# One-hots for five windows by two-tensor comparisons, with tiles that cover 7, 9 or 5 destinations

**Trace summary.** How to read it: one execution, slowest core, us unless ns; L and a number is a source line. 1 busy time by engine, 2 the same in 40 slices (tenths; PEclk the granted TensorE clock), 3 DMA queues, 4 the chain that set the end, 5 groups by cost and what they waited for, 6 DMA issues and landing times. The chain is left out here.

```text
span 4716.5 us, 86665 instructions
## 1 busy us (share of the span) xinstructions
PE 3592.1 (76%) x22511; PEld 2376.8 (50%) x22512; DVE 2991.8 (63%) x9870; ACT 1545.2 (33%) x4049; POOL 3462.8 (73%) x3374
## 2 busy tenths in 40 slices
PE   5478888749999899999973766676666666766674
PEld 3223333324444545445432666666666666666664
DVE  8999999831131312213133788878888888888887
ACT  0089999830010100001011333333333333333331
POOL 2178888877777777777777777777777777777772
PEclk8899999969999999999986999999999999999998
DMA  9424434589999899999963444444444444444442
GB/s 374 157 87 167 163 144 144 154 229 351 330 306 354 280 353 325 319 353 300 354 224 100 130 132 131 131 132 131 131 132 131 131 131 132 131 131 132 131 131 71
DMA packets 361978, 928.00 MB, mean 197 GB/s; under 512 B 75778, under 2 KB 193486, under 8 KB 360086
## 3 DMA queue, kind: packets, MB, share of 16 engines
q1 hardware_dynamic: 202230, 549.20, 34.2%
q0 software_dynamic: 143248, 319.88, 24.3%
q10 hardware_dynamic: 16400, 57.93, 3.2%
HBM read 726.32 MB, written 200.41 MB: 196 GB/s over the span
## 5 line engine op out<-in xcount | busy, mean ns | idle before, releaser
L940 POOL DMA_INDIRECT records<-recs,pos x1562 | 1733.7, 1110 | 472.8 <-issue 463.0
L1554 POOL DMA_INDIRECT kv<-kv_table,rec x1616 | 1550.6, 960 | 496.6 <-issue 474.9
L1101 PE MATMUL ps<-adj,mh 128*128 128x500 f16 (+1 forms) x6370 | 1313.8, 368 | 16.3 <-DVE ticks L1266 15.1
L1589 PE MATMUL ps<-msg,ohf 128*128 128x136 f32 x3232 | 494.0, 297 | 631.5 <-DVE msg L1652 631.3
L1101 PEld LDWEIGHTS ps<-adj,mh 128*128 128x128 f16 x6370 | 621.2, 98 | 688.1 <-issue 30.0
L1589 PEld LDWEIGHTS ps<-msg,ohf 128*128 128x128 f32 x3232 | 412.1, 194 | 706.6 <-DVE h L1666 352.6
L719 PE MATMUL ps<-h,deg 128*128 128x490 f16 x1875 | 493.0, 372 | 105.4 <-DVE h L621 87.0
L621 DVE TENSOR_SCALAR h<-deg,h 128x490 f16<-128x490 f16 x1875 | 546.4, 345 | 0.0
L1262 DVE TENSOR_TENSOR adj<-adj,quarter 128x128 f16<-128x128 f16 (+25 forms) x305 | 45.7, 208 | 764.2 <-DMA adj<-adj_full 736.4
L1619 ACT ACTIVATE msg<-scores 128x32 f32<-128x32 f32 x404 | 92.6, 229 | 1287.8 <-DVE scores L1647 1287.8
L1578 PE MATMUL ps<-qn,oht 128*128 x3232 | 440.6, 281 | 0.3 <-ACT at L1612 0.2
(11 more groups left out here) (255 smaller groups left out, 4182.4 us busy)
## 6 DMA issues: line engine op xcount, KB each, us to landing
adj<-adj_full SPq DMA_DIRECT2D x420, 875.0 KB, 5.9
adj_full<-blk SPq DMA_DIRECT2D x12, 6125.0 KB
records<-deg ACTq DMA_DIRECT2D x1, 56576.0 KB, 164.2
rec<-records SPq DMA_DIRECT2D x404, 136.0 KB
recs<-in_edge_attr POOLq DMA_DIRECT2D x71, 704.0 KB
kv<-kv_table,rec POOLq DMA_INDIRECT x1616
records<-recs,pos POOLq DMA_INDIRECT x1563
adj<-adj_tail SPq DMA_DIRECT2D x35, 437.5 KB, 3.7
```

What stands on the lines that cost most here:

```text
L940: G.indirect_dma_start(out=k.rec_d, out_offset=bass.IndirectOffsetOnAxis(ap=k.pos[:, at:at + 1], axis=0), in_=k.recs[:, q, j, :], in_offse ...
L1101: last = mm(bank, mh[:, part, hi, :], adj[:, c, x * width:(x + 1) * width], start=(hi == 0 and part == 0), stop=True, skip_group_check=True)
L1554: G.indirect_dma_start(out=kv[:, q, j, :], out_offset=None, in_=k.kv_d, in_offset=bass.IndirectOffsetOnAxis(ap=rec[:, q, j, RD:RD + 1].bit ...
L1589: last = mm(PS[:, 6 + q % S, j // 2 * MW:(j // 2 + 1) * MW], ohf[:, q, j, :], msg[:, q, j, :], start=(j % 2 == 0), stop=(j % 2 == 1))
```

**Starting point.**

- time, median of 3 runs: 4732.04 us (4731.92 to 4741.76)
- profiled execution: time, span: 4718.21 us, 4716.5 us
- adjacency stage (span time): about 250 to 925 us
- in 250 to 925: busy PE, DVE, ACT, POOL: 570.61, 673.49, 635.92, 569.65 us
- convolutions and projections: to about 2533 us
- first one-hot of the attention: 2594 us
- granted TensorE clock, 250 to 925: 0.99 of full speed

**Reference program.**

```python
src = concat([edge_index[0], loops]); dst = concat([edge_index[1], loops])
deg = segment_sum(ones, dst); norm = deg[src]**-0.5 * deg[dst]**-0.5
h = normalise(leaky(batchnorm(x @ W1 + b1)))
for _ in range(5):
    m = h @ W
    agg = segment_sum(m[src] * norm[:, None], dst) + bias     # = adjacency product
    h = leaky(batchnorm(agg))
# then: attention over the same edges with edge_attr_64, residuals, layernorms
```

**Change tried.** The values per edge are kept in fp16, each twice in a row. VectorE compares, for five windows in one instruction, two tensors: the row of numbers, repeated for each tile, and the pairs, repeated along the columns. Source tiles are counted in 50s for a destination instead of 49s. Tile 0 of a window covers destinations 0 to 6, tile 1 destinations 1 to 9, tile 2 destinations 5 to 9, so their one-hots and products have 350, 450 and 250 columns. ScalarE makes no one-hots. The preparation writes the pairs and counts the edges that the tiles cover; if any edge is not covered, the general path runs, as before. There are two buffers of five windows.

```diff
-WC = NB * WD
+HC = NB + 1
+WC = HC * WD
-LS = 10
-BY_ACT = (0, 1, 3)
+COVER = ((0, 7), (1, 10), (5, 10))
...
-                windows = k.wcode.rearrange("p (g j c) -> p j c g", j=WPP, c=WT)
                 for j in range(WPP):
                     v.wait_ge(turned, WPP + j + 1)
-                    V.tensor_copy(windows[:, j, :, :], PS[:, 4 + j % 4, 0:WT * WP].rearrange("p (c g) -> p c g", c=WT)).then_inc(taken, 1)
+                    V.tensor_copy(k.wcode[:, :, j, :, :].rearrange("p g c o -> p c g o"), twice(PS, j)).then_inc(taken, 1)
...
-            def windows(w0, xs):
-                for x in xs:
-                    w, q, lq = v.snap(w0 + x) if type(w0) is not int else w0 + x, x % SL, x % LS
-                    v.wait_ge(done, w + 1)
-                    for c in range(WT):
-                        if c == 0 or x % WPP not in BY_ACT:
-                            V.tensor_scalar(ohl[:, lq, c * P:(c + 1) * P], codes[:, 0:P], k.wlo[:, bass.ds(w * WT + c, 1)], None, ALU.is_equal)
-                    for c in range(WT):
-                        last = V.tensor_scalar(ohc[:, q, c, :], codes[:, :], k.wcode[:, bass.ds(w * WT + c, 1)], None, ALU.is_equal)
-                    last.then_inc(ready, 1)
+            def numbers(n, low, wide):
+                return codes[:, low:low + wide].rearrange("p (o c) -> p o c", o=1).broadcast_to([P, n, wide])
+
+            def spread(of, n, wide):
+                return of.rearrange("p (t x) o -> p t x o", x=1).broadcast_to([P, n, wide // 2, 2])
+
+            def pairwise(of, n):
+                return of.rearrange("p t (x o) -> p t x o", o=2)
+
+            def five(f, q):
+                if type(f) is not int or f > 0:
+                    v.wait_ge(done, f * WPP - WPP + SL)
+                own = bass.ds(f, 1)
+                n = WPP * WT
+                V.tensor_tensor(pairwise(ohl[:, q, :, :], n), pairwise(numbers(n, 0, P), n),
+                                spread(k.wlo[:, own, :, :, :].rearrange("p g j c o -> p (g j c) o"), n, P), ALU.is_equal)
+                for c, (least, end) in enumerate(COVER):
+                    wide = (end - least) * HC
+                    to = ohc[q][:, begin[c]:begin[c] + WPP * wide].rearrange("p (t x) -> p t x", t=WPP)
+                    last = V.tensor_tensor(pairwise(to, WPP), pairwise(numbers(WPP, least * HC, wide), WPP),
+                                           spread(k.wcode[:, own, :, c, :].rearrange("p g j o -> p (g j) o"), WPP, wide), ALU.is_equal)
+                last.then_inc(ready, 1)
...
-            def window(b, y, q, lq):
+            def window(b, y, q):
...
+                slot, x = y // WPP % 2, y % WPP
+                if x == 0:
+                    five = b * GB + y // WPP + 1
+                    pe.wait_ge(ready, pe.snap(five) if type(b) is not int else five)
                 pe.wait_ge(put, w + 1)
-                if y % WPP in BY_ACT:
-                    pe.wait_ge(ready_lo, (b * GB + y // WPP) * PAIRS + BY_ACT.index(y % WPP) + 1)
-                pe.wait_ge(ready, w + 1)
-                for c in range(WT):
-                    last = nc.tensor.matmul(PS[:, q, 0:WC], ohl[:, lq, c * P:(c + 1) * P], ohc[:, q, c, :], start=(c == 0), stop=(c == WT - 1))
+                for c, (least, end) in enumerate(COVER):
+                    wide = (end - least) * HC
+                    at = begin[c] + x * wide
+                    last = nc.tensor.matmul(PS[:, q, least * HC:end * HC], ohl[:, slot, x * WT + c, :], ohc[slot][:, at:at + wide],
+                                            start=(c == 0), stop=(c == WT - 1), skip_group_check=True)
                 last.then_inc(done, 1)
...
-            def distances(w, n):
-                for j in range(2):
-                    at = w * WT + 1 + j
-                    last = A.activation(away[:, n, j, :], codes[:, 0:P], ACT.Abs,
-                                        bias=k.wlo[:, bass.ds(at, 1)] if type(at) is not int else k.wlo[:, at:at + 1], scale=-1.0)
-                last.then_inc(away_ready, 1)
-
-            def onehots(lq, n, nth):
-                act.wait_ge(away_ready, nth + 1)
-                A.activation(ohl[:, lq, P:WT * P], away[:, n, :, :].rearrange("p j c -> p (j c)"), ACT.Relu, bias=1.0, scale=-1.0).then_inc(ready_lo, 1)
```

More of the change, by code:

```diff
@@ L44 @@
 NWT = NW * WT
-LS = 10
-BY_ACT = (0, 1, 3)
-PAIRS = len(BY_ACT)
+COVER = ((0, 7), (1, 10), (5, 10))
 AT_LO, AT_CODE = 4384, 0
@@ L134, in build @@
         k.thr = k.sb("thr", [P, WPP], FP32)
-        k.wlo, k.wcode = k.deg[:, AT_LO:AT_LO + NWT], k.h[:, AT_CODE:AT_CODE + NWT]
+        k.wlo, k.wcode = (of[:, at:at + NWT].bitcast(FP16).rearrange("p (g j c o) -> p g j c o", j=WPP, c=WT, o=2)
+                          for of, at in ((k.deg, AT_LO), (k.h, AT_CODE)))
         k.iota, k.identb = k.sb("iota_b", [P, P], BF16), k.sb("identb", [P, P], BF16)
@@ L222, in prepare @@
         below = sb("below", [P, WPP], FP32)
-        found = sb("found", [P, 4], FP32)
+        found = sb("found", [P, 12], FP32)
         allones = sb("allones", [P, 32], FP32)
@@ L261, in prepare, with twice @@
         full = E - TE
+        def twice(ps, j):
+            return ps[:, 4 + j % 4, 0:WT * WP].rearrange("p (c g o) -> p c g o", c=WT, o=1).broadcast_to([P, WT, WP, 2])
         with nc.Block() as block:
@@ L432, in _ @@
                 for j in range(WPP):
-                    last = V.tensor_scalar(codef[0:WP, j, :], codef[0:WP, j, :], k.thr[0:WP, j:j + 1], float(NB), ALU.subtract, ALU.mult)
+                    last = V.tensor_scalar(codef[0:WP, j, :], codef[0:WP, j, :], k.thr[0:WP, j:j + 1], float(HC), ALU.subtract, ALU.mult)
                 L(last)
-                for c, least in enumerate((-0.5, WC - 0.5)):
-                    last = V.tensor_scalar(flat(wsrc).bitcast(FP32), flat(codef), least, None, ALU.is_ge, ALU.add, accum_out=found[0:WP, c:c + 1])
-                    L(last)
@@ L438, in _ @@
-                V.tensor_tensor(found[0:WP, 2:3], found[0:WP, 0:1], found[0:WP, 1:2], ALU.subtract).then_inc(found_ready, 1)
+                tiles = lambda t, c: t[0:WP, :, c * P:(c + 1) * P]
+                for c, (least, end) in enumerate(COVER):
+                    for n, d in enumerate((least, end)):
+                        L(V.tensor_scalar(tiles(wsrc, c).bitcast(FP32), tiles(codef, c), d * HC - 0.5, None, ALU.is_ge, ALU.add,
+                                          accum_out=found[0:WP, 2 * c + n:2 * c + n + 1]))
@@ L439, in _ @@
+                ends_of = found[0:WP, 0:2 * WT].rearrange("p (c n) -> p n c", n=2)
+                L(V.tensor_tensor(found[0:WP, 6:6 + WT], ends_of[:, 0, :], ends_of[:, 1, :], ALU.subtract))
+                V.tensor_reduce(found[0:WP, 9:10], found[0:WP, 6:6 + WT], AX.X, ALU.add).then_inc(found_ready, 1)
                 V.tensor_tensor(flat(codef), flat(codef), flat(wdst).bitcast(FP32), ALU.add).then_inc(halves_made, 1)
-                windows = k.wcode.rearrange("p (g j c) -> p j c g", j=WPP, c=WT)
@@ L441, in _ @@
                 for j in range(WPP):
                     v.wait_ge(turned, WPP + j + 1)
-                    V.tensor_copy(windows[:, j, :, :], PS[:, 4 + j % 4, 0:WT * WP].rearrange("p (c g) -> p c g", c=WT)).then_inc(taken, 1)
+                    V.tensor_copy(k.wcode[:, :, j, :, :].rearrange("p g c o -> p c g o"), twice(PS, j)).then_inc(taken, 1)
                 v.wait_ge(found_summed, 1)
-                L(V.tensor_scalar(found[0:1, 3:4], PS[0:1, 3, 0:1], float(E), None, ALU.not_equal))
-                L(V.tensor_copy(k.gb[0:1, LEAD + NPR + 9:LEAD + NPR + 10], found[0:1, 3:4]))
+                L(V.tensor_scalar(found[0:1, 10:11], PS[0:1, 3, 0:1], float(E), None, ALU.not_equal))
@@ L448, in _ @@
+                L(V.tensor_copy(k.gb[0:1, LEAD + NPR + 9:LEAD + NPR + 10], found[0:1, 10:11]))
             @block.scalar
@@ L460, in _ @@
                                          accum_out=at[0:WP, 0, j:j + 1]).then_inc(heads_counted, 1)
-                windows = k.wlo.rearrange("p (g j c) -> p j c g", j=WPP, c=WT)
                 act.wait_ge(ge_summed, 1)
@@ L464, in _ @@
                     act.wait_ge(turned, j + 1)
-                    nc.scalar.activation(windows[:, j, :, :], PS[:, 4 + j % 4, 0:WT * WP].rearrange("p (c g) -> p c g", c=WT),
-                                         ACT.Copy).then_inc(taken, 1)
+                    nc.scalar.activation(k.wlo[:, :, j, :, :].rearrange("p g c o -> p c g o"), twice(PS, j), ACT.Copy).then_inc(taken, 1)
             @block.tensor
@@ L526, in _ @@
                 pe.wait_ge(found_ready, 1)
-                nc.tensor.matmul(PS[0:32, 3, 0:1], allones[0:WP, :], found[0:WP, 2:3], start=True, stop=True).then_inc(found_summed, 1)
+                nc.tensor.matmul(PS[0:32, 3, 0:1], allones[0:WP, :], found[0:WP, 9:10], start=True, stop=True).then_inc(found_summed, 1)
 def adjacency(k):
@@ L535, in adjacency @@
     PUT = 4
-    STEP, TAKEN = 20, 6
+    STEP, TAKEN = 4, 6
     GB = BW // WPP
@@ L551, in adjacency @@
```

(77 more changed lines are left out.)

**Outcome.** The kernel now needs 1.1% less time.

The changed kernel takes 4682.92 us (median of 4 runs, 4681.33 to 4683.98) against 4731.98 us: a ratio of 0.9891, 95% interval 0.9874 to 0.9909. That is 49 us faster, less than a third of the 165 us forecast. The time lies outside the range of the forecast (4515 to 4650 us). The profiled executions (4718.21 and 4683.98 us) differ by 34 us; the profiled one of before was the shortest of its kernel, so 15 of the 49 us lie in executions that no trace shows.

A forecast was written before the change was run, and what follows sets the result against it. Two chains were taken to bound the attention's start: VectorE's stage with the convolutions, and GpSimd's scatter. The scatter ending about 130 + 35 = 165 us earlier, attention unchanged, gave 4567 us, range 4515 to 4650 us.

The forecast's parts named there:

- 165 us forecast: End of GpSimd's scatter: about 130 us from the shorter adjacency stage plus 35 us from 25 more scatters, to 2430 us.
- VectorE was the limit of the stage: Adjacency stage, about 250 to 925 us: VectorE's wide comparisons set the pace, 1.09 us a window, 681 us for 625.
- five windows at 4.1 us on VectorE: Adjacency stage: four two-tensor comparisons of 7170 elements, 3.5 us plus 0.4 to 0.6 fixed cost, against 5.45 us.
- 4.4 with TensorE's share: Adjacency stage, five windows: TensorE comes close at 4.3 us, unevenly spread, so 4.4 us was taken.
- the stage at 550 us: Adjacency stage at 4.4 us for five windows: 550 us, about 130 us less.
- 0.484: VectorE's two-tensor operations: ns an element, from 160 to 220 ns between 4 and 128 fp16 elements.
- two chains: Before the attention: VectorE's stage with the convolutions, ending at 2405 us, and GpSimd's scatter, ending at 2430 us.
- the cost of a scatter beside the new comparisons: GpSimd in the adjacency stage: issue 1107 ns instead of 1598, a scatter about 1.5 us instead of 2.0.
- 365 in the stage: GpSimd in the adjacency stage: some 365 scatters in 550 us instead of 340 in 681 us.
- that row: Profile row of the kernel before: a scatter issue takes 1107 ns beside fp32 operations with two tensors from SBUF.

**Why the prediction was wrong.**

**The main cause.** The attention starts when GpSimd has scattered the last edge record. The kernel gained 49 us and not the 165 us forecast because an issue of that scatter got slower in the stage that got shorter, 1755 ns for 1598, where the forecast had it get faster, 1107 ns. Nearly every issue waits for the end of the VectorE operation that is running 0.13 us after it starts, when that operation reads two tensors from SBUF. The new comparisons are such operations, 0.80 to 1.33 us long and back to back, so an issue that takes 970 ns without a wait took 1755 ns on the mean. With the row of numbers read from PSUM instead, and nothing else of the stage changed, VectorE kept its pace, the issue took 969 ns and the kernel 4524.6 us, 158 us less than the changed one.

**Right: VectorE was the limit of the stage, and the new comparisons relieve it.** The forecast put five windows at 4.1 us on VectorE, 4.4 with TensorE's share, and the stage at 550 us. It took 515 us, 4.12 us for five windows, and VectorE waited only 10.4 us for TensorE between 300 and 700 us. The stage ended 160 us earlier, where 130 were forecast. The 4.1 us were in part luck: an element cost 0.525 ns and not 0.484, which makes 3.76 us of the 7170 elements, and the fixed cost was lower than the 0.4 to 0.6 us assumed (about 0.3 us, an estimate from the starts of successive groups of five windows, 4.04 us apart). The Trainium skill, "VectorE: DVE Perf Modes", section "What auto-detection actually checks", states that an operation with two tensors reaches at best the mode of two elements at once, and takes it if every tensor is 16-bit with steps of one; the 0.525 ns agree with it.

**Right: the time goes through the scatter, too.** The forecast named two chains, this stage with the convolutions and GpSimd's scatter, and that the later one starts the attention. The attention itself did not change: from its first one-hot to the end are 4716.5 - 2594.4 = 2122 us before and 4682.2 - 2560.7 = 2122 us after.

**Wrong: the cost of a scatter beside the new comparisons.** This is the step that failed. The forecast took 1107 ns for an issue, read from seven scatters beside fp32 operations on two SBUF tensors, and with it 1.5 us for a scatter and 365 in the stage. Measured were 1755 ns, 2.16 us for a scatter with its share of the fetches (400 us for 185), and 238 in the stage, where the kernel before had 334 in its longer one. The sum: the stage ends 160 us earlier, but 334 - 238 = 96 scatters are left over, at 1.35 us each outside the stage 130 us; 30 us remain, and the last scatter did start 34 us earlier (2552.4 for 2586.1 us), as much as the profiled executions differ. The convolutions' gain beyond that became a wait: VectorE idled 201.3 us for the records, 61.5 before.

**Why that row misled.** The seven scatters beside fp32 operations were no measure of how much other two-tensor operations slow GpSimd. The operations there were 0.704 us apart and the scatters 1.41 us, two operations exactly: scatter and VectorE had fallen into step, and 0.14 us was what was left to the next end. With other lengths the same wait is another number: comparisons of half the length gave 1168 ns, the full ones 1755 ns, the same number of elements in both.

**The rival explanation.** That the stage's load as a whole slows the scatter is excluded twice: with the row of numbers in PSUM the engines were as busy as in the changed kernel and an issue took 969 ns, and with each comparison cut in two, the same elements and still both tensors from SBUF, it took 1168 ns. The second also speaks against the mere amount that VectorE reads from SBUF, which was the same. The Trainium skill, "SBUF — State Buffer", section "SBUF: two separate sides", states that VectorE and GpSimd share one pair of ports, that whichever starts first has it for the whole instruction while the other is blocked, and that on VectorE's side this concerns operations in a mode that uses two ports and, against a GpSimd operation that reads SBUF, those with two SBUF inputs. The traces agree where it matters here: the lengths of 97% of the scatters in the changed stage follow from a wait for the end of the running operation, within 60 ns, and with one tensor in PSUM none of the 357 scatters of the stage took over 1.05 us. They show more in one place: with the halved comparisons one issue waited 50.5 us, through 95 such ends.

**What stays open.** In the kernel before, the one-tensor comparisons delayed an issue to 1598 ns although each was only 0.3 us long. The wait there does not follow the ends of single operations: 242 of the 257 issues that were held up by more than 0.1 us got in 0.06 to 0.12 us after the last 128-column comparison of a group ended and the 490-column ones began; ends between two comparisons of one width seldom let them in. Why, no run took apart. Nor is it known why a single issue waited 50.5 us beside the halved comparisons.

**What to carry to other kernels.**

A change that speeds one engine up can slow another that the result also waits for: before a faster form of an operation is counted, see which other engine waits for it, and how long one instruction of it is. Where GpSimd issues indirect DMAs beside VectorE, an operand that is read again and again may be put into PSUM: here that cost VectorE no time and took 158 us off the kernel, where comparisons of half the length took off 72. And a mean taken beside a regular stream of operations can be a beat of two rhythms; compare the two periods before the number is carried elsewhere.

**What the runs showed of the hardware that was not expected.**

- An indirect DMA issue of GpSimd took 0.97 us and paid up to the whole rest of VectorE's running two-tensor operation on top, up to 0.98 us beside operations of 0.80 to 1.33 us.
- Reading one of the two tensors from PSUM changed the length of VectorE's fp16 comparisons by under 1% (1325 to 1320 ns for 2250 elements) and removed the wait (1755 to 969 ns an issue).
- A single issue can starve: one scatter took 51.49 us beside back-to-back VectorE operations of 0.41 to 0.86 us, until VectorE paused for 31 ns (seen once).
- Beside one-tensor comparisons of 128 and 490 columns the wait of an issue ended where VectorE changed from the narrow to the wide ones (242 of 257 held up by more than 0.1 us).
